# Gathers without a bound on their indices in three edge passes of a graph network

## The chip, the cores and the metric

One core of a Trainium2 chip. The metric is the device time of one execution of the whole program in microseconds. All rows below come from one execution taken by the hardware profiler. The engines are called PE (matmul), DVE (vector), ACT (activation), POOL (GpSimd) and SP (DMA issue); a "q" behind the name is the engine's sequencer, which decodes its instructions.

## The reference

Four graph layers with residuals run over 12,500 nodes of 64 features and 200,000 edges. `h` is the normed and clipped node table ahead of each layer. `src` are the edges' source nodes, `dst` their targets, sorted by `dst`.

```python
# layer 0: nine edge types, both directions, last of three weight sets, mean over a node's edges
x = x + relational(h, src, dst, edge_type_9)
# layer 1: mean, max, min and deviation of m = h[src] per dst, three scalings, a linear map, batch norm
x = x + pna(h, src, dst)
# layer 2
x = x + segment_sum(h[dst], src)
# layer 3
e = relu(h[src] + edge_attr_32 @ We.T + be)
agg = segment_sum(e, dst)
x = x + relu((h + agg) @ W1.T + b1) @ W2.T + b2
```

The layers 1 to 3 each need one row of the node table per edge: 200,000 gathered rows of 256 B.

## The kernel before

The nodes are padded to 98 tiles of 128 (`NPAD` = 12544 rows), the edges to 1568 tiles of 128 (`TILES`, `EPAD` = 200704). An edge's lane is one of the 128 partitions, and along a partition lie 1568 consecutive edges, so that sums over runs of equal nodes are made along the partition, one edge after the other, with a gate that is 0 where a new run begins.

The program is a chain of stages. First the edges are sorted by source and prepared (to about 890 us), then come `relational()`, `norm(1)`, `pna_edges()`, `pna_nodes()`, `norm(2)`, `sum_edges()`, `add_sums()`, `norm(3)`, `gine_edges()` and `gine_nodes()`. Each `norm` writes the node table to DRAM (`htab[0]`, `htab[1]`, `htab[2]`, 12544 rows of 64 fp32).

The three edge passes `pna_edges`, `sum_edges` and `gine_edges` have one frame. The edge tiles are taken in groups of four (`GRP`), four groups (`PAR`) to a loop body, 392 groups in a pass. For a group:

- DVE copies four columns of node numbers, one number per partition and tile, to `win[:, g, :]` (`sources`, lines 1394, 1684, 1808) and counts `win_ready`.
- POOL waits for `win_ready` and for the buffer `G[:, g]` to be free (`max_done`, `sum_done` or `x_done`, four groups back), and issues four indirect DMAs, each of which fetches 128 rows of the node table, the row of partition p by the number in `win[p, g, k]` (lines 1372, 1673, 1774). Each counts 16 on `gathered[g]` when its data has landed.
- In `pna_edges` ACT squares and negates the rows (lines 1382, 1384), and DVE keeps running sums and running maxima (lines 1406, 1410). In `sum_edges` DVE keeps running sums (line 1695). In `gine_edges` PE multiplies the edge attributes (line 1789), DVE adds them to the gathered rows (line 1816), ACT clips and DVE keeps running sums (line 1828).
- SP stores the four tiles of running sums to `r1`, `r2` or `r3`. One row per node, that of its last edge, is fetched from there later, by the helper `fetch` (line 1067).

Nothing holds POOL but `win_ready` and the free buffer, and both are given four groups ahead. The order of the gathers is that of POOL's queue.

An indirect DMA gets its index column as `IndirectOffsetOnAxis(win[:, g, k:k + 1], 0)`. With `bounds_check=NPAD - 1` each index is compared with 12543; a row whose index is greater is not copied, and `oob_is_err=True` makes that an error. All nodes' numbers, those of the padding too, are at most 12543 (`LAST`). All indirect DMAs of the kernel have such a bound: besides the three lines named, line 623 (`ask`), 701, 1067 (`fetch`), and 1342 and 1345 (`carry_over`).

Of the kernel before, what the change touches and what calls it, by code (L numbers as in the profile page):

```python
# [33 lines left out]
NPAD = NT * P  # L34
# [69 lines left out]
def build(nc, x3, srcL, dstL, dstprev, typeL, dstM, heads, attrT, w0, w1, b1r, gam, bet,  # L104
          weT, g1T, g1b, g2T, g2b, out):
    ctx = ExitStack()
    with ctx:
# [5 lines left out]
        def unique(name):  # L113
            names[name] = names.get(name, 0) + 1
            return f"{name}_{names[name]}"

        def sem(name):
            return ctx.enter_context(nc.semaphore(name))

        def sems(name, n):  # L120
            return [sem(f"{name}{i}") for i in range(n)]
# [4 lines left out]
        htab = [nc.dram_tensor(f"htab{i}", [NPAD, F], FP32).ap() for i in range(3)]  # L126
# [99 lines left out]
        with ExitStack() as st:  # L226
            def tmp(name, shape, dt=FP32):
                return st.enter_context(nc.sbuf_tensor(unique(name), shape, dt))
# [158 lines left out]
            win = tmp("win", [P, 2, CH], I32)  # L387
# [962 lines left out]
        def pna_edges():  # L1350

            win_ready, gathered = sem("pe_win_ready"), sems("pe_gathered", PAR)
            parts_done, sum_done, max_done = sem("pe_parts"), sem("pe_sum"), sem("pe_max")
            sent = sems("pe_sent", 2)
            with ExitStack() as st:
                def tmp(name, shape, dt=FP32):
                    return st.enter_context(nc.sbuf_tensor(unique(name), shape, dt))
                win = tmp("win", [P, PAR, GRP], I32)
                G = tmp("G", [P, PAR, GRP, 3 * F])
                Wo = tmp("Wo", [P, 2, GRP, 4 * F])  # L1360
                out_v = r1.rearrange("(p t) f -> p t f", p=P)

                with nc.Block() as block:
                    @block.gpsimd
                    def _(pool):
                        def gather(i, g):
                            n = i * PAR + g
                            pool.wait_ge(win_ready, n + 1)
                            wait(pool, max_done, (n - PAR) * GRP + GRP)
                            pool.sem_inc(pool_passed, 1)  # L1370
                            for k in range(GRP):
                                pool.indirect_dma_start(  # L1372
                                    G[:, g, k, F:2 * F], None, htab[0],
                                    bass.IndirectOffsetOnAxis(win[:, g, k:k + 1], 0),
                                    bounds_check=NPAD - 1, oob_is_err=True).then_inc(gathered[g], 16)
                        pipeline(pool, gather)

                    @block.scalar
                    def _(act):
                        def parts(i, g):  # L1380
                            act.wait_ge(gathered[g], i * (GRP * 16) + GRP * 16)
                            act.activation(G[:, g, :, 2 * F:3 * F], G[:, g, :, F:2 * F], ACT.Square  # L1382
                                           ).then_inc(parts_done, 1)
                            act.activation(G[:, g, :, 0:F], G[:, g, :, F:2 * F], ACT.Copy, scale=-1.0  # L1384
                                           ).then_inc(parts_done, 1)
                        pipeline(act, parts)

                    @block.vector
                    def _(dve):

                        dve.memset(Wo[:, 1, GRP - 1, :], 0.0).then_inc(sum_done, 1)

                        def sources(n, g):
                            dve.tensor_copy(win[:, g, :], by_dst["row"][:, bass.ds(n * GRP, GRP)]  # L1394
                                            ).then_inc(win_ready, 1)

                        def runs(i, g):
                            n, b = i * PAR + g, g % 2
                            dve.wait_ge(parts_done, n * 2 + 2)
                            wait(dve, sent[b], (i * 2 + g // 2) * 16)  # L1400
                            sources(n + PAR, g)
                            for k in range(GRP):
                                before = Wo[:, b, k - 1, :] if k else Wo[:, 1 - b, GRP - 1, :]
                                t = bass.ds(n * GRP + k, 1)
                                dve.wait_ge(sum_done, n * GRP + k + 1)
                                dve.scalar_tensor_tensor(Wo[:, b, k, 0:2 * F], before[:, 0:2 * F],  # L1406
                                                         by_dst["gate"][:, t], G[:, g, k, F:3 * F], ALU.mult, ALU.add
                                                         ).then_inc(sum_done, 1)
                                wait(dve, max_done, n * GRP + k)
                                dve.scalar_tensor_tensor(Wo[:, b, k, 2 * F:4 * F], before[:, 2 * F:4 * F],  # L1410
                                                         gate_max[:, t], G[:, g, k, 0:2 * F], ALU.add, ALU.max
                                                         ).then_inc(max_done, 1)

                        for g in range(PAR):
                            sources(g, g)
                        pipeline(dve, runs)

                    @block.sync
                    def _(sp):
                        def store(i, g):  # L1420
                            n, b = i * PAR + g, g % 2
                            sp.wait_ge(sum_done, n * GRP + GRP + 1)
                            sp.sem_inc(sp_passed, 1)
                            sp.wait_ge(max_done, n * GRP + GRP)
                            sp.sem_inc(sp_passed, 1)
                            sp.dma_start(out_v[:, bass.ds(n * GRP, GRP), :], Wo[:, b, :, :]).then_inc(sent[b], 16)
                        pipeline(sp, store)
                        for b in range(2):
                            sp.wait_ge(sent[b], ITERS * PAR // 2 * 16)
                carry_over(r1, 4 * F, Wo[:, 1, GRP - 1, :], by_dst, with_max=True)  # L1430
# [222 lines left out]
        def sum_edges():  # L1653

            win_ready, gathered, sum_done, sent = (
                sem("se_win"), sems("se_gathered", PAR), sem("se_sum"), sems("se_sent", 2))
            with ExitStack() as st:
                def tmp(name, shape, dt=FP32):
                    return st.enter_context(nc.sbuf_tensor(unique(name), shape, dt))
                win = tmp("win", [P, PAR, GRP], I32)  # L1660
                G = tmp("G", [P, PAR, GRP, F])
                Wo = tmp("Wo", [P, 2, GRP, F])
                out_v = r2.rearrange("(p t) f -> p t f", p=P)
                with nc.Block() as block:  # L1664
                    @block.gpsimd
                    def _(pool):
                        def gather(i, g):
                            n = i * PAR + g
                            pool.wait_ge(win_ready, n + 1)
                            wait(pool, sum_done, (n - PAR) * GRP + GRP + 1)  # L1670
                            pool.sem_inc(pool_passed, 1)
                            for k in range(GRP):
                                pool.indirect_dma_start(  # L1673
                                    G[:, g, k, :], None, htab[1], bass.IndirectOffsetOnAxis(win[:, g, k:k + 1], 0),
                                    bounds_check=NPAD - 1, oob_is_err=True).then_inc(gathered[g], 16)
                        pipeline(pool, gather)

                    @block.vector
# [68 lines left out]
        def gine_edges():  # L1747

            wl, win_ready, gathered, attr_in = (
                sem("ge_wl"), sem("ge_win"), sems("ge_gathered", PAR), sems("ge_attr", 2))  # L1750
            e_done, x_done, d_done, sum_done, sent = (
                sem("ge_e"), sem("ge_x"), sem("ge_d"), sem("ge_sum"), sems("ge_sent", 2))
            with ExitStack() as st:
                def tmp(name, shape, dt=FP32):
                    return st.enter_context(nc.sbuf_tensor(unique(name), shape, dt))
                win = tmp("win", [P, PAR, GRP], I32)
                G = tmp("G", [P, PAR, GRP, F])
# [5 lines left out]
                with nc.Block() as block:  # L1763
                    @block.gpsimd
                    def _(pool):
                        pool.memset(attr[EDGE_F:EDGE_F + 1, :, :], 1.0).then_inc(wl, 1)

                        def gather(i, g):
                            n = i * PAR + g
                            pool.wait_ge(win_ready, n + 1)  # L1770
                            wait(pool, x_done, n - PAR + 1)
                            pool.sem_inc(pool_passed, 1)
                            for k in range(GRP):
                                pool.indirect_dma_start(  # L1774
                                    G[:, g, k, :], None, htab[2], bass.IndirectOffsetOnAxis(win[:, g, k:k + 1], 0),
                                    bounds_check=NPAD - 1, oob_is_err=True).then_inc(gathered[g], 16)
                        pipeline(pool, gather)

                    @block.tensor
# [260 lines left out]
```

## Time and profile before

| what | value |
|---|---|
| median of 3 runs | 8127.92 us (8127.45 to 8130.5) |
| the profiled execution | 8132.09 us |
| its span in the trace | 8130.3 us |
| instructions in the trace | 69566 |
| `pna_edges`, first to last gather | 1262.1 to 3330.5 us |
| `sum_edges`, first to last gather | 3636.6 to 5698.8 us |
| gathers in the three passes | 4704 |
| POOL busy | 5915.4 us |

A row of the groups of instructions gives line, engine, operation, tiles, count, then busy time in us and the mean length of one in ns, then the engine's idle time ahead of them and what ended it. In a timeline a row is: start in us, length in us, engine, line, operation, and in brackets the idle time ahead of it with what released it. "issue" stands where the engine waited for nothing that the profile shows. The slices are 40 equal parts of the span, each digit the busy share in tenths. In a row of the stretches each engine has its busy time and in brackets its number of instructions; behind them stand the granted clock of PE as a share of full speed, the share of the DMA engines, and GB/s.

### The profile page before, as it was taken

The numbers are of one execution on the slowest core, as the hardware profiler recorded it, in microseconds if no ns is written. First come the engines' busy times: TensorE is split into PE (matmuls) and PEld (weight loads), VectorE is DVE, ScalarE is ACT, GpSimd is POOL, SyncE is SP. The second block draws the span as 40 slices with busy tenths as digits, with TensorE's granted clock in tenths as the row PEclk, the third lists the DMA queues.
The fourth block names the chain that finished last, engine by engine and source line by source line (L and its number), as shares of the span: only waits on it lengthen the run. The fifth ranks groups of instructions, "written<-read, shape, count | busy, mean of one in ns | idle before, by whom it ended". The sixth has DMA issues, their size and how long they took to land. (4 is left out here: it accounts for less than half of the span.)

```text
span 8130.3 us, 69566 instructions
## 1 busy us (share of the span) xinstructions
PE 1236.7 (15%) x5571; PEld 1007.0 (12%) x5571; DVE 3441.4 (42%) x9405; ACT 790.6 (10%) x2379; POOL 5915.4 (73%) x5920
## 2 busy tenths in 40 slices
PE   0000370000000000220000000000033333333336
PEld 0000240000000000220000000000033333333333
DVE  9985695444444444572222222222223333333332
ACT  0000371111111111110000000000000000000001
POOL 7887436777777777627777777777577777777776
PEclk9996795555555555665555555555555555555555
DMA  1011003333333333312222222222122222222221
GB/s 53 16 25 46 14 0 110 123 125 123 125 123 125 123 125 123 102 38 49 50 50 49 50 49 50 50 50 50 35 61 63 63 62 63 62 62 63 62 62 43
DMA packets 369617, 552.98 MB, mean 68 GB/s; under 512 B 119437, under 2 KB 219917, under 8 KB 367952
## 3 DMA queue, kind: packets, MB, share of 16 engines
q1 hardware_dynamic: 198162, 364.93, 12.1%
q0 software_dynamic: 171136, 186.18, 11.7%
q10 hardware_dynamic: 288, 1.57, 0.1%
q14 instruction: 26, 0.21, 0.0%
q8 instruction: 5, 0.08, 0.0%
HBM read 218.74 MB, written 330.35 MB: 68 GB/s over the span
## 5 line engine op out<-in xcount | busy, mean ns | idle before, releaser
L1673 POOL DMA_INDIRECT G<-htab,win x1568 | 1585.6, 1011 | 602.2 <-issue 475.7
L1372 POOL DMA_INDIRECT G<-htab,win x1568 | 1591.9, 1015 | 530.4 <-issue 366.8
L1774 POOL DMA_INDIRECT G<-htab,win x1568 | 1584.1, 1010 | 478.4 <-issue 449.8
L1789 PE MATMUL bank<-We,attr 33*128 33x64 f32 x3136 | 764.3, 422 | 1477.3 <-DMA attr<-attrT 1475.5
L1789 PEld LDWEIGHTS bank<-We,attr 33*128 33x128 f32 x3136 | 696.9, 325 | 1544.8 <-issue 866.1
L1816 DVE TENSOR_TENSOR D<-G,bank 128x256 f32<-128x256 f32 x392 | 165.1, 421 | 1272.2 <-DMA G<-htab,win 1267.5
L1684 DVE COPY win<-row_src 128x4 int32 (+1 forms) x396 | 70.7, 179 | 1369.2 <-DMA G<-htab,win 1369.2
L1306 PE MATMUL bank<-ident,Wo 128*128 128x128 f32 (+1 forms) x4 | 1.4, 414 | 4263.9 <-PEq L1664 2130.4
L1394 DVE COPY win<-row_dst 128x4 int32 (+1 forms) x396 | 77.2, 196 | 1128.4 <-ACT G L1384 1128.4
L1406 DVE SCALAR_TENSOR_TENSOR Wo<-Wo,gate_dst,G 128x128 f32<-128x128 f32 x1568 | 543.3, 346 | 12.5
L1410 DVE SCALAR_TENSOR_TENSOR Wo<-Wo,gate_max,G 128x128 f32<-128x128 f32 x1568 | 542.3, 346 | 0.0
L1306 PEld LDWEIGHTS bank<-ident,Wo 128*128 128x128 f32 (+1 forms) x4 | 0.5, 166 | 4264.6 <-issue 4264.6
L1695 DVE SCALAR_TENSOR_TENSOR Wo<-Wo,gate_src,G 128x64 f32<-128x64 f32 x1568 | 448.4, 286 | 179.4
L1828 DVE SCALAR_TENSOR_TENSOR Wo<-Wo,gate_dst,D 128x64 f32<-128x64 f32 x1568 | 449.4, 287 | 164.0 <-DVE Wo L1828 7.6
L1067 POOL DMA_INDIRECT R<-r,win x294 | 310.9, 1057 | 113.2 <-issue 79.8
L1799 ACT ACTIVATE D<-D 128x256 f32<-128x256 f32 x392 | 163.3, 417 | 1915.8 <-DVE D L1816 1915.8
L1382 ACT ACTIVATE G<-G 128x256 f32<-128x256 f32 x392 | 163.1, 416 | 1803.9 <-DMA G<-htab,win 1803.9
L451 DVE TENSOR_TENSOR Z<-Z 128x1024 f32<-128x1024 f32 x156 | 229.9, 1473 | 5.4
L452 DVE TENSOR_TENSOR Z<-Z 128x1024 f32<-128x1024 f32 x156 | 221.0, 1417 | 0.0
L1270 DVE TENSOR_REDUCE res<-prod 128x64 f32<-128x1152 f32 x98 | 209.4, 2136 | 0.9 <-ACT prod L1239 0.9
L1319 ACT ACTIVATE lasts<-bank 64x128 f32<-64x128 f32 (+1 forms) x3 | 0.9, 309 | 2103.7 <-PE bank L1308 2103.7
L1239 ACT ACTIVATE prod<-bank,C 128x64 f32<-128x64 f32 x882 | 191.8, 334 | 80.7 <-DVE res L1270 77.8
(314 smaller groups left out, 2950.9 us busy)
## 6 DMA issues: line engine op xcount, KB each, us to landing
r<-Wo SPq DMA_DIRECT2D x392, 512.0 KB, 2.9
r<-Wo SPq DMA_DIRECT2D x784, 128.0 KB, 1.9
G<-htab,win POOLq DMA_INDIRECT x4704, 2.5
attr<-attrT SPq DMA_DIRECT2D x392, 64.0 KB, 1.9
htab<-HY SPq DMA_DIRECT2D x6, 1568.0 KB, 5.2
type_sums<-HY SPq DMA_DIRECT2D x1, 6272.0 KB, 18.1
R<-r,win POOLq DMA_INDIRECT x294, 2.5
X<-x SPq DMA_DIRECT2D x1, 3136.0 KB, 19.8
```

The lines of the kernel that those rows point to most:

```text
L451: step(dve.tensor_tensor(outs[0], ins[0], ins[1], ALU.min))
L452: step(dve.tensor_tensor(outs[1], ins[0], ins[1], ALU.max))
L1067: pool.indirect_dma_start(R[:, q, k, :], None, table, bass.IndirectOffsetOnAxis(win[:, q, k:k + 1], 0), bounds_check=limit, oob_is_err=Tru ...
L1270: dve.tensor_reduce(res[:, k, :], prod[:, k, :, :].rearrange("p r f -> p f r"), AX.X, ALU.add).then_inc(summed, 1)
L1372: pool.indirect_dma_start(G[:, g, k, F:2 * F], None, htab[0], bass.IndirectOffsetOnAxis(win[:, g, k:k + 1], 0), bounds_check=NPAD - 1, oob ...
L1406: dve.scalar_tensor_tensor(Wo[:, b, k, 0:2 * F], before[:, 0:2 * F], by_dst["gate"][:, t], G[:, g, k, F:3 * F], ALU.mult, ALU.add).then_in ...
L1410: dve.scalar_tensor_tensor(Wo[:, b, k, 2 * F:4 * F], before[:, 2 * F:4 * F], gate_max[:, t], G[:, g, k, 0:2 * F], ALU.add, ALU.max).then_i ...
L1673: pool.indirect_dma_start(G[:, g, k, :], None, htab[1], bass.IndirectOffsetOnAxis(win[:, g, k:k + 1], 0), bounds_check=NPAD - 1, oob_is_er ...
L1695: dve.scalar_tensor_tensor(Wo[:, b, k, :], before, by_src["gate"][:, bass.ds(n * GRP + k, 1)], G[:, g, k, :], ALU.mult, ALU.add).then_inc( ...
L1774: pool.indirect_dma_start(G[:, g, k, :], None, htab[2], bass.IndirectOffsetOnAxis(win[:, g, k:k + 1], 0), bounds_check=NPAD - 1, oob_is_er ...
L1789: mm = pe.matmul(bank[b][:, k * F:k * F + F], attr[:, b, k * P:k * P + P], We[:, :], start=True, stop=True)
L1828: dve.scalar_tensor_tensor(Wo[:, b, k, :], before, by_dst["gate"][:, bass.ds(n * GRP + k, 1)], D[:, b, k, :], ALU.mult, ALU.add).then_inc( ...
```

## The change

At the three gathers of the edge passes the arguments `bounds_check=NPAD - 1, oob_is_err=True` are left out. Indices, tables, destinations, order, semaphores and waits are the same; the other indirect DMAs keep their bound.

```diff
@@ -1371,8 +1371,7 @@
                             for k in range(GRP):
                                 pool.indirect_dma_start(
                                     G[:, g, k, F:2 * F], None, htab[0],
-                                    bass.IndirectOffsetOnAxis(win[:, g, k:k + 1], 0),
-                                    bounds_check=NPAD - 1, oob_is_err=True).then_inc(gathered[g], 16)
+                                    bass.IndirectOffsetOnAxis(win[:, g, k:k + 1], 0)).then_inc(gathered[g], 16)
                         pipeline(pool, gather)
 
                     @block.scalar
@@ -1671,8 +1670,7 @@
                             pool.sem_inc(pool_passed, 1)
                             for k in range(GRP):
                                 pool.indirect_dma_start(
-                                    G[:, g, k, :], None, htab[1], bass.IndirectOffsetOnAxis(win[:, g, k:k + 1], 0),
-                                    bounds_check=NPAD - 1, oob_is_err=True).then_inc(gathered[g], 16)
+                                    G[:, g, k, :], None, htab[1], bass.IndirectOffsetOnAxis(win[:, g, k:k + 1], 0)).then_inc(gathered[g], 16)
                         pipeline(pool, gather)
 
                     @block.vector
@@ -1772,8 +1770,7 @@
                             pool.sem_inc(pool_passed, 1)
                             for k in range(GRP):
                                 pool.indirect_dma_start(
-                                    G[:, g, k, :], None, htab[2], bass.IndirectOffsetOnAxis(win[:, g, k:k + 1], 0),
-                                    bounds_check=NPAD - 1, oob_is_err=True).then_inc(gathered[g], 16)
+                                    G[:, g, k, :], None, htab[2], bass.IndirectOffsetOnAxis(win[:, g, k:k + 1], 0)).then_inc(gathered[g], 16)
                         pipeline(pool, gather)
```

## Rows read from the trace of the kernel before

**Rows 1.** The page: busy times over the span, slices of POOL

```profile
PE 1236.7 (15%) x5571; PEld 1007.0 (12%) x5571; DVE 3441.4 (42%) x9405; ACT 790.6 (10%) x2379; POOL 5915.4 (73%) x5920
...
POOL 7887436777777777627777777777577777777776
```

**Rows 2.** Table by stretches: the three edge passes

```profile
1262.00:3332.00 2070.00, 0.00 (x0) 0.00 (x0) 932.19 (x3519) 282.17 (x782) 1591.91 (x1568) 0.50 0.38 124
3636.00:5700.00 2064.00, 0.00 (x0) 0.00 (x0) 516.86 (x1955) 0.00 (x0) 1585.61 (x1568) 0.50 0.21 50
5894.00:7956.00 2062.00, 764.34 (x3136) 696.87 (x3136) 628.15 (x2342) 162.88 (x391) 1583.92 (x1568) 0.50 0.25 62
```

**Rows 3.** Groups of instructions on the page: gathers; busy, mean ns | idle

```profile
L1673 POOL DMA_INDIRECT G<-htab,win x1568 | 1585.6, 1011 | 602.2 <-issue 475.7
L1372 POOL DMA_INDIRECT G<-htab,win x1568 | 1591.9, 1015 | 530.4 <-issue 366.8
L1774 POOL DMA_INDIRECT G<-htab,win x1568 | 1584.1, 1010 | 478.4 <-issue 449.8
```

**Rows 4.** Timeline of the second pass: start us, length us, engine, line

```profile
4800.18 1.01 POOL L1673 DMA_INDIRECT G<-htab,win  x1 [0.30 <-issue]
4801.49 1.01 POOL L1673 DMA_INDIRECT G<-htab,win  x1 [0.30 <-issue]
...
4802.81 1.03 POOL L1673 DMA_INDIRECT G<-htab,win  x1 [0.30 <-issue]
```

**Rows 5.** Waits of POOL, 1400 to 3310 us: total, times, longest

```profile
POOL G L1372 <- issue: 338.2, 1110, 0.3
POOL G L1372 <- DVE win L1394: 103.0, 338, 0.3
```

**Rows 6.** Waits of DVE over the span, the three passes

```profile
DVE win L1684 <- DMA G<-htab,win: 1369.2, 392, 7.1
DVE D L1816 <- DMA G<-htab,win: 1267.5, 391, 7.4
DVE win L1394 <- ACT G L1384: 1128.4, 392, 8.0
```

**Rows 7.** Line 1673, 4803.4 to 4805.3 us: durations, first and last start

```profile
L1673 POOLq MOVE  x4: 29/29/29, 4803.5 to 4805.0; - x4
```

**Rows 8.** Groups of POOL: a comparison and the shortest operation

```profile
L658 POOL TENSOR_SCALAR up_to<-up_to 128x896 f32<-128x896 f32 x14 | 44.0, 3140 | 2.8 <-POOL up_to L653 2.8
...
L284 POOL IOTA lane_base<- 128x1 f32 x1 | 0.1, 142 | 0.1
```

**Rows 9.** Single lines: shortest/median/longest gather in ns

```profile
L1372 POOL DMA_INDIRECT G<-htab,win x1568: 1006/1010/1162, 1262.1 to 3330.5; - x196
...
L623 POOL DMA_INDIRECT R<-type_sums,win x98: 1006/1012/8295, 553.9 to 739.6; - x98
...
L1067 POOL DMA_INDIRECT R<-r,win x294: 1006/1010/6730, 3353.4 to 8107.6; - x147
```

**Rows 10.** DMA issues on the page: median us to landing

```profile
G<-htab,win POOLq DMA_INDIRECT x4704, 2.5
```

**Rows 11.** Waits of POOL over the span, before two passes

```profile
POOL G L1372 <- DVE win L1394: 162.6, 361, 52.9
...
POOL G L1673 <- DVE win L1684: 124.7, 1, 124.7
```

**Rows 12.** Timeline of the first pass: a gather beside DVE's group

```profile
1279.86 0.36 DVE L1394 COPY win<-row_dst 128x4 int32<-128x4 int32 x1 [2.11 <-ACT G L1384]
...
1280.20 0.35 DVE L1410 SCALAR_TENSOR_TENSOR Wo<-Wo,gate_max,G 128x128 f32<-128x128 f32 x1
...
1280.55 1.14 POOL L1372 DMA_INDIRECT G<-htab,win  x1 [0.30 <-DVE win L1394]
```

**Rows 13.** Timeline during the sort: gathers beside DVE

```profile
306.10 1.23 DVE L451 TENSOR_TENSOR Z<-Z 128x1024 f32<-128x1024 f32 x1
306.20 2.02 POOL L623 DMA_INDIRECT dst_rows<-dstM,win  x1 [0.30 <-issue]
```

## The prediction, made before the change was run

> **What bounds the kernel now.** Read first the page's busy times and POOL's slices [rows 1]: POOL is busy 73% of the span, DVE 42%, nobody else above 15%. From slice 6 to the end POOL stands at 7 tenths, and a queue that is back to back can look like that if every instruction is followed by a fixed pause. The table by stretches says where this is [rows 2]. The three edge passes take 2070, 2064 and 2062 us, together 6196 of the 8130.3 us, and in each POOL runs its 1568 gathers; DVE is busy for 932, 517 and 628 us there, PE at most 764 us, and the DMA engines have a share of 0.38 at most.
>
> Then the groups of instructions [rows 3]: the three gather lines have 1568 instructions each, of 1015, 1011 and 1010 ns. The timeline of POOL in the second pass shows their beat [rows 4]: a gather every 1.31 to 1.32 us, 1.01 us of it busy and 0.30 us idle, and the pause is named "issue", which is to say that nothing in the profile releases the gather. The waits of POOL within the steady part of the first pass [rows 5] agree: the longest single wait is 0.3 us, whatever name stands before it. So "DVE win" there is no true wait: it has the length of the ordinary pause. The indices and the free buffer that POOL needs are always there in time. DVE on the other hand waits 1128, 1369 and 1268 us for what the gathers bring in the three passes [rows 6]. In all three passes the path is POOL's own queue, and the time of a pass is 1568 times the distance from one gather to the next: 2064 / 1568 = 1.316 us in the second pass. A nanosecond on each of the 4704 gathers is 4.7 us of the kernel.
>
> **The change part by part.** Three call sites lose the bound. No data, buffer, semaphore, wait or order changes, and the other gathers (the page's lines 623, 701, 1067, 1342 and 1345) keep theirs. Two things can go.
>
> First, the register move. Each gather of line 1673 is accompanied by a MOVE of 29 ns on POOL's sequencer [rows 7], and the other two lines have the same; as the bound is the one operand of the call that is a constant in a register, I take these 4704 moves to be the bound being loaded. If they lay on the path they would be worth 4704 x 29 ns = 136 us. They don't: the narrow stretch shows the four MOVEs of a group from 4803.5 to 4805.0 us, so one each 0.5 us, while the gathers themselves start 1.31 us apart. The sequencer gets through a group of four in some 2.1 us and POOL needs 5.26. It runs ahead and then stands. I cost the moves at nothing; the cover is POOL's execution of the gathers before, over 3 us per group, and would be gone only if a gather took less than about 0.52 us from start to start.
>
> Second, the comparison itself: 128 indices against one number inside the execution of each gather. The trace has no gather without a bound, so this price is bounded by neighbours. From below, by streaming: POOL's own comparison (is_le, line 658) goes through 896 values per partition in 3140 ns, 3.5 ns for each column of 128 values [rows 8]. If the comparison costs only this, 4704 x 3.5 ns = 16.5 us. From above, by a whole instruction: the shortest operation on one value per partition takes 142 ns [rows 8], and a comparison woven into a gather should cost no more than an instruction of its own: 4704 x 142 ns = 668 us. The ends are a factor of 40 apart. The gather touches indices one at a time rather than as a stream (1010 ns for 128 rows is 7.9 ns a row, and it is the same for rows of every size [rows 9], so it is made of work per index and of fixed work, not of bytes), which speaks against the lowest end; but a comparison is a small part of what is done for an index, which speaks against the upper end. With nothing nearer I take the geometric middle, 22 ns, or 0.17 ns an index. Below nothing: dropping a comparison can't add work by itself, but a different form may run in another way; the loss is priced among the rivals.
>
> The sum: 4704 x 22 ns = 104 us off. All of it lies on the path as long as nobody else becomes late. The next limit is far: with a gather each 1.29 us a group takes 5.2 us, while DVE needs 932 / 392 = 2.4 us a group in the first pass. Even at 142 ns less (1.17 us) the group takes 4.7 us. Data lands 2.5 us after issue [rows 10] and POOL may be up to three groups ahead of its use, so no latency comes up either. The stores of the first pass bring the DMA share to 0.38, and it would rise by the same 2%, to 0.39. The start of each pass (POOL idle 52.9 and 124.7 us before the first gather of the first two [rows 11]) and all node stages stay.
>
> The profiled execution took 8132.09 us, its span 8130.3, so 1.8 us lie around the span; its 8132.09 - 104 = 8028. The median of the runs, 8127.92, is 4.2 us lower, and I subtract from it: 8127.9 - 104 = 8024 us.
>
> The rule that weighs against this is not in the trace but can be held beside it. The rows show 1.01 us for a gather that reads and compares 128 indices. The Trainium skill, page DMA: Bandwidth & Descriptors, section Latency and other measured facts, puts the first byte of any transfer issued by GpSimd at about 1 us and calls that the emission overhead; a plain transfer has no indices to compare. By it 128 descriptors cost the 1.01 us alone, the comparison costs nothing that shows, and the sum would be 0 instead of 104 us. No plain transfer issued by POOL is in this trace, so the two can't be told apart here.
>
> **The rivals.**
> No cost (35 in 100). The comparison is always made, against the largest number when no bound is given, or it is done while something slower is under way. Speaks for it: the shortest duration of every gather in the kernel, with rows from 32 B (eight fp32 of type_sums) to 1 KB (256 fp32 of r1), is the same 1006 ns [rows 9], as if one fixed sequence were run whatever it is given. Against: all of those have a bound, so they say nothing of its price. The MOVEs vanish, nothing else does, and the time is 8128 us, within 10. The Trainium skill, page GPSIMD Engine Reference, section When to use GPSIMD, has a pair of cores at this work, one for the read descriptors, one for the write descriptors; if the one that does not need the indices ends last, the comparison hides behind it.
>
> Slower through a new meeting with DVE (15 in 100). In the first pass most gathers take 1.01 us, but one that starts 0.7 us after DVE's copy of the indices, within the eight long DVE instructions, takes 1.14 us [rows 12]; under the heavy DVE work of the sort one takes 2.02 us [rows 13]. So DVE's work at the wrong moment of a gather costs 0.13 us. If the changed form shifts the beat so that one gather of each group starts at that moment, the first pass loses 392 x 0.13 = 51 us, and with nothing saved the time is 8179 us. The 51 us are 11 ns for each of the 4704 gathers, so it decides the sign where the comparison saves less than that; at 22 ns saved there is still a gain of 53 us. Against it: DVE's group is released by the gathers themselves, so both move together, and a mean of 1015 ns says that such meetings are rare now.
>
> A larger saving (part of my forecast's sign, some 15 of its 50 in 100): each index is handled by a branch that disappears, and 60 to 142 ns go; 282 to 668 us, down to 7460 us.
>
> The change doesn't do what it says: a bound put in by default would leave the MOVEs in the trace and the time at 8128 us; it is inside the 35.
>
> **How the numbers follow.** Forecast, the comparison costs 3.5 to 142 ns: 50 in 100, time 8024 us, its own range 7460 to 8111. No cost: 35. Slower: 15. Two tenths of a per cent, 16 us, is what a measurement of this kernel can tell from no change, and it is 3.5 ns a gather, so the cases fall on the classes as they stand: faster 0.50, same 0.35, slower 0.15. The range goes from the upper bound of the price, 7460 us, to the rival of the loss with a little above it, 8190 us. Less than 5 in 100 lies on either side.
>
> **What would show it.** Right: the MOVEs of the three lines gone, the median of a gather at about 990 ns or the pause of 0.30 us shorter, each pass 35 us shorter, DVE's waits for G shorter by the same, the other gathers still at 1010 ns. The ones with a bound, in the same trace, are the control. No cost: gathers at 1010 ns and 1.315 us apart with the MOVEs gone. Slower: a mean well above the median, and the long ones at one phase of DVE's group. Wrong in the reading of the bound: a saving per gather that is not a saving of the pass, with POOL idle on "DVE win" or "DVE Wo" for more than 0.3 us at a time.

## The result

The changed kernel takes 7848.9 us (median of 4 runs, 7847.2 to 7856.3) where the kernel before takes 8129.2 (4 runs): 0.9657 of it, with a 95% interval of 0.9640 to 0.9673. That is 280 us less, or 280.3 / 4704 = 59.6 ns for each gather that lost its bound. The forecast had the sign and the place, but its size was 104 us, 22 ns a gather.

The page of the changed kernel: number of instructions, and busy times over the span.

```profile
span 7848.0 us, 64862 instructions
...
PE 1239.4 (16%) x5571; PEld 1009.5 (13%) x5571; DVE 3430.9 (44%) x9405; ACT 789.6 (10%) x2379; POOL 5632.1 (72%) x5920
```

69566 - 64862 = 4704 instructions are gone, the register moves of [rows 7], one for each gather. POOL's busy time fell by 5915.4 - 5632.1 = 283.3 us [rows 1], and the span by 282.3. So the gain is time inside POOL's instructions, 280.7 us of it in the three gathers. The groups of instructions on the same page (busy us, mean ns | idle us):

```profile
L1672 POOL DMA_INDIRECT G<-htab,win x1568 | 1481.5, 945 | 602.1 <-issue 475.7
L1372 POOL DMA_INDIRECT G<-htab,win x1568 | 1515.3, 966 | 530.4 <-issue 330.6
L1772 POOL DMA_INDIRECT G<-htab,win x1568 | 1484.1, 946 | 478.8 <-issue 392.4
...
L1067 POOL DMA_INDIRECT R<-r,win x294 | 309.8, 1054 | 114.6 <-issue 79.5
```

Beside [rows 3]: the idle time ahead of the gathers is the same to 0.4 us in all three lines (602.2, 530.4, 478.4 before), and the busy time fell by 104, 77 and 100 us. Line 1067, which kept its bound, is where it was. Two things are to be seen. A gather without a bound is 66 ns shorter, three times the forecast; and the first pass (line 1372) got only three quarters of that. The single lines (shortest/median/longest ns) say that this is no matter of the typical gather, whose median fell from 1010 to 945 ns here as well, but of some long ones:

```profile
L1372 POOL DMA_INDIRECT G<-htab,win x1568: 940/945/1272, 1259.8 to 3251.6; - x196
...
L1672 POOL DMA_INDIRECT G<-htab,win x1568: 940/944/1005, 3558.9 to 5516.9; - x196
...
L1772 POOL DMA_INDIRECT G<-htab,win x1568: 940/944/1006, 5711.8 to 7672.9; - x196
```

The timeline of the second pass shows the new beat, 1.25 us for the 1.31 to 1.32 of [rows 4], with the same pause:

```profile
4700.99 0.94 POOL L1672 DMA_INDIRECT G<-htab,win  x1 [0.31 <-issue]
...
4702.24 0.94 POOL L1672 DMA_INDIRECT G<-htab,win  x1 [0.30 <-issue]
4703.49 0.94 POOL L1672 DMA_INDIRECT G<-htab,win  x1 [0.30 <-issue]
```

And nobody else became the bound. In the table by stretches each pass is shorter by what its gathers gave (2070, 2064 and 2062 us in [rows 2]), and POOL waits for nothing longer than its own pause (waits of POOL, 1400 to 3240 us of the first pass: total, times, longest):

```profile
1260.00:3253.00 1993.00, 0.00 (x0) 0.00 (x0) 925.54 (x3519) 282.16 (x782) 1515.07 (x1568) 0.50 0.39 129
3559.00:5518.00 1959.00, 0.00 (x0) 0.00 (x0) 515.56 (x1955) 0.00 (x0) 1481.38 (x1568) 0.50 0.21 52
5712.00:7674.00 1962.00, 764.42 (x3136) 696.85 (x3136) 625.57 (x2342) 162.84 (x391) 1483.87 (x1568) 0.50 0.26 65
```

```profile
POOL G L1372 <- issue: 304.1, 998, 0.3
POOL G L1372 <- DVE win L1393: 106.0, 348, 0.3
POOL G L1372 <- DVE Wo L1409: 31.4, 103, 0.3
```

Two questions are left for experiments: what in a bound costs 66 ns, and why the first pass keeps some 27 us of it.

### The profile page after: what moved, and what is told of

Its sections match the earlier page's. It is cut to its first block and busy times, and to the rows that moved or that the text cites. A ratio compares the mean times of both kernels' runs of the same rounds, so it can differ in the third digit from the quotient of the medians.

```text
span 7848.0 us, 64862 instructions
## 1 busy us (share of the span) xinstructions
PE 1239.4 (16%) x5571; PEld 1009.5 (13%) x5571; DVE 3430.9 (44%) x9405; ACT 789.6 (10%) x2379; POOL 5632.1 (72%) x5920
## 5 line engine op out<-in xcount | busy, mean ns | idle before, releaser
L1672 POOL DMA_INDIRECT G<-htab,win x1568 | 1481.5, 945 | 602.1 <-issue 475.7
L1372 POOL DMA_INDIRECT G<-htab,win x1568 | 1515.3, 966 | 530.4 <-issue 330.6
L1772 POOL DMA_INDIRECT G<-htab,win x1568 | 1484.1, 946 | 478.8 <-issue 392.4
L1067 POOL DMA_INDIRECT R<-r,win x294 | 309.8, 1054 | 114.6 <-issue 79.5
```

The source lines that it names most:

```text
L1067: pool.indirect_dma_start(R[:, q, k, :], None, table, bass.IndirectOffsetOnAxis(win[:, q, k:k + 1], 0), bounds_check=limit, oob_is_err=Tru ...
L1372: pool.indirect_dma_start(G[:, g, k, F:2 * F], None, htab[0], bass.IndirectOffsetOnAxis(win[:, g, k:k + 1], 0)).then_inc(gathered[g], 16)
L1672: pool.indirect_dma_start(G[:, g, k, :], None, htab[1], bass.IndirectOffsetOnAxis(win[:, g, k:k + 1], 0)).then_inc(gathered[g], 16)
L1772: pool.indirect_dma_start(G[:, g, k, :], None, htab[2], bass.IndirectOffsetOnAxis(win[:, g, k:k + 1], 0)).then_inc(gathered[g], 16)
```

## Is it the comparison, or the reporting of an error?

```diff
-                                    bounds_check=NPAD - 1, oob_is_err=True).then_inc(gathered[g], 16)
+                                    bounds_check=NPAD - 1, oob_is_err=False).then_inc(gathered[g], 16)
```

> The bound stays on the three edge passes, only oob_is_err is False instead of True (an index over the bound would be skipped silently; there is none). My theory is that the comparison itself costs the 66 ns by which a gather shortened from 1010 to 944 ns: then gathers stay at 1010 ns and the time at 8129 us within 10. The rival is that the 66 ns belong to the reporting of an error: then the gathers fall to about 944 ns and the time to 7849 us.

Measured: 8078.0 us, 50 us less than the 8128.2 of the kernel before beside it (one run of each). My theory, all for the comparison, had 8129, the rival, all for the report, 7849, so both missed. The single lines of this kernel:

```profile
L1673 POOL DMA_INDIRECT G<-htab,win x1568: 992/997/1058, 3623.8 to 5665.9; - x196
```

The median is 997 ns: of the 66 ns, 13 belong to the reporting of an error (they are paid though no index is out of bounds) and 53 to having a bound at all. The moves are still there. The busy time of the three gather lines fell by 58 us; 4704 x 13 ns would be 61, and the first pass again gave less than the others (17 us beside 20 and 22).

## Does the cost grow with the number of indices?

The prediction reasoned from 7.9 ns a row. Two kernels leave work out: in the second and third pass each gather fetches only the first 64, or 32, partitions, with the bound in the second pass and without it in the third.

```diff
-                                    G[:, g, k, :], None, htab[1], bass.IndirectOffsetOnAxis(win[:, g, k:k + 1], 0),
+                                    G[0:32, g, k, :], None, htab[1], bass.IndirectOffsetOnAxis(win[0:32, g, k:k + 1], 0),
...
-                                    G[:, g, k, :], None, htab[2], bass.IndirectOffsetOnAxis(win[:, g, k:k + 1], 0),
-                                    bounds_check=NPAD - 1, oob_is_err=True).then_inc(gathered[g], 16)
+                                    G[0:32, g, k, :], None, htab[2], bass.IndirectOffsetOnAxis(win[0:32, g, k:k + 1], 0)).then_inc(gathered[g], 16)
```

> Leaves work out: in sum_edges and gine_edges each gather fetches only partitions 0 to 63 (the buffer is zeroed once before the pass), sum_edges with the bound, gine_edges without; pna_edges as before. If the comparison costs the same for each index (66 ns / 128 = 0.52 ns), the two medians differ by 33 ns. If it is a fixed cost of the bounded form, they differ by 66 ns. If a fixed part and a part per index share it, in between. The length of either against 1010 and 944 ns gives the part per row of a whole gather: if the gather is all work per row it falls to half, 505 and 472 ns.

> As the run with 64 rows, with 32 rows a gather (work left out in the same way). Cost per index alone: the medians of the bounded and the unbounded pass differ by 16 to 17 ns. Fixed cost alone: 66 ns. With the lengths at 128 and 64 rows this gives a line: if the three lie on one, its slope is the time per row and its offset the fixed part of a gather.

Single lines, 64 rows (line 1677 with the bound, line 1781 without):

```profile
L1677 POOL DMA_INDIRECT G<-htab,win x1568: 945/952/1014, 3630.5 to 5603.9; - x196
...
L1781 POOL DMA_INDIRECT G<-htab,win x1568: 893/899/958, 5793.8 to 7683.3; - x196
```

and 32 rows:

```profile
L1677 POOL DMA_INDIRECT G<-htab,win x1568: 913/917/983, 3640.7 to 5559.8; - x196
...
L1781 POOL DMA_INDIRECT G<-htab,win x1568: 857/862/923, 5751.8 to 7583.0; - x196
```

The medians together, in ns:

| rows of a gather | with bound | without | difference |
|---|---|---|---|
| 128 | 1010 | 944 | 66 |
| 64 | 952 | 899 | 53 |
| 32 | 917 | 862 | 55 |

A quarter of the rows takes 91% of the time. From 32 to 128 rows a gather without a bound grows by 82 ns, 0.85 ns a row, so some 835 ns of its 944 don't depend on the rows; with the bound it is 93 ns, 0.97 a row, and 886 fixed. The three points don't lie quite on a line (1.1 to 1.2 ns a row below 64, 0.7 to 0.9 above), so these are means. By the two ends, the price of the bound is about 51 ns for each instruction and 15 ns, 0.12 an index, for its 128 indices. That is a mean too: the price is flat from 32 to 64 rows (55 and 53 ns) and grows only towards 128, and fewer than 32 rows were not run. Both pure theories are refuted; the fixed one is nearer. The times, 7857.9 and 7757.9 us, agree with a gather that stays the bound of its pass whatever it fetches.

## Were the register moves on the path?

> The changed kernel, with a register move of a constant put back in front of each of its 4704 gathers, into a register that nothing reads. Theory: the sequencer runs ahead of the gathers, so the moves of 29 ns are hidden and the time is that of the changed kernel, 7849 us within 8. Rival: the moves lie on the path and were part of the saving: 4704 x 29 ns = 136 us more, 7985 us.

This run can't say: the trace has no move at the three gathers, and the page begins with

```profile
span 7854.3 us, 64862 instructions
```

which is the count of the changed kernel. The moves were left out of the program when it was built, I take it because nothing reads the register, and its 7856.1 us are one more run of the changed kernel. The question was put again with work that stays:

```diff
                             for k in range(GRP):
+                                pool.sem_inc(pool_passed, 1)
+                                pool.sem_inc(pool_passed, 1)
                                 pool.indirect_dma_start(
```

> The changed kernel with two extra semaphore counts on GpSimd's sequencer ahead of each of the 4704 gathers (17 ns each in the trace of the kernel before; nothing waits for them). It puts the question that the run with moves could not, since its moves, read by nobody, were left out of the program: the instruction count of that run is that of the changed kernel. Theory: the sequencer runs ahead of the gathers, so 34 ns or more of its own work for each gather are hidden, as the 29 ns of the moves were: 7849 us within 8. Rival: sequencer work lies on the path: 4704 x 34 ns = 160 us more, 8009 us.

Here each of the two added lines is in the trace, 1568 times a pass (line 1373 alone):

```profile
L1373 POOLq EVENT_SEMAPHORE  x1568: 17/17/17, 1261.1 to 3235.7; - x196
```

and the time is 7850.3 us, ratio 0.9649 (0.9633 to 0.9665) to the kernel before, where the changed kernel has 0.9657. The idle time ahead of the gathers of the second and third pass is that of the changed kernel to 0.2 us (602.3 and 478.8). Twice 17 ns of sequencer work for each gather cost nothing that can be measured, so the 29 ns of a move, which have the same place, cost nothing either. That the move itself is free was not run by itself.

## Why the first pass keeps some of it

In the first pass the long gathers follow a pattern. The timeline of the changed kernel there:

```profile
2502.30 0.35 DVE L1405 SCALAR_TENSOR_TENSOR Wo<-Wo,gate_dst,G 128x128 f32<-128x128 f32 x1
2502.49 0.97 POOL L1372 DMA_INDIRECT G<-htab,win  x1 [0.30 <-DVE win L1393]
...
2503.77 1.01 POOL L1372 DMA_INDIRECT G<-htab,win  x1 [0.30 <-issue]
...
2505.09 0.94 POOL L1372 DMA_INDIRECT G<-htab,win  x1 [0.30 <-issue]
```

The gather that starts 0.19 us after the first of DVE's eight sums takes 0.97 us, the one that starts 1.47 us after it 1.01, the next, clear of the sums, 0.94. Is it DVE's copy of the indices, DVE's sums, or the DMA traffic? Moving the copy behind the sums shifts the sums against the gathers and leaves all work as it is:

```diff
                             wait(dve, sent[b], (i * 2 + g // 2) * 16)
-                            sources(n + PAR, g)
                             for k in range(GRP):
...
                                                          ).then_inc(max_done, 1)
+                            sources(n + PAR, g)
```

> The changed kernel with one line moved: in pna_edges DVE copies the next indices behind the eight running sums of a group instead of ahead of them. No work is left out. After the change the gathers of pna_edges have a mean of 966 ns where those of the other two passes have 945; the long ones (up to 1.07 us) start 0.30 to 0.45 us or 1.65 to 1.75 us after the copy, so at one phase of DVE's sums. Theory (a gather's length depends on its phase to DVE's sums): the sums now start about 0.2 us earlier against the gathers, all phases move, and the mean of line 1372 moves away from 966 ns, either way, between 944 (7815 us) and 1010 ns (7918 us). Rival (the long ones come from the copy of the indices, or from DMA traffic): with the copy late the first leaves a mean of about 945 and 7815 us with the long ones now near the copy, the second leaves 966 ns and 7849 us.

> The kernel before, with the same line moved in pna_edges. It has a mean of 1015 ns in that pass where the median is 1010, so little to win: if the phase of DVE's sums matters the mean can go up by as much as it may come down in the changed kernel, up to 1080 ns (+100 us, 8229 us); if only the copy matters it falls to 1010 ns (8121 us); if neither, 8129 us.

Groups of instructions of the two, line 1372 of the changed kernel with the copy last, then of the kernel before with the copy last:

```profile
L1372 POOL DMA_INDIRECT G<-htab,win x1568 | 1503.7, 959 | 530.4 <-issue 371.1 <-DVE win L1393 159.2
```

```profile
L1372 POOL DMA_INDIRECT G<-htab,win x1568 | 1607.6, 1025 | 530.3 <-issue 451.2 <-DVE win L1394 79.1
```

The same edit takes 11.6 us off the changed kernel's gathers and puts 15.7 us on those of the kernel before. The whole times follow: 7839.9 us (0.9640, 0.9624 to 0.9656, not clear of the changed kernel's interval) and 8151.1 us (1.0023, 1.0013 to 1.0032). The copy is no longer there when the sums begin, and long gathers still stand beside the sums, so the copy is not their cause. DMA traffic is not settled by this: its amount was not touched, but the stores follow the sums and so moved with them.

Then DVE's sums were shifted the other way, by useless copies ahead of them:

```diff
                             sources(n + PAR, g)
+                            dve.tensor_copy(idle[:, g, :], by_dst["row"][:, bass.ds(n * GRP, GRP)])
```

> The changed kernel with one useless copy of four numbers a partition added on DVE in pna_edges, ahead of a group's eight sums. It adds 392 x 0.17 us = 67 us of work to DVE. In the traces so far a gather of that pass is longer by 50 to 120 ns if it starts 0.10 to 0.20, 0.35 to 0.45, 0.60 to 0.70 or 1.45 to 1.50 us after the group's first sum, and by nothing at the other offsets; the changed kernel's gathers lie at 0.00 to 0.25 and 1.25 to 1.50 us. The copy starts the sums about 0.2 us later, which puts them at -0.20 to 0.05 and 1.05 to 1.30 us. Theory of the offset: the pass loses nearly all of its 35 us of excess and the time falls to 7815 to 7830 us, with more work on DVE. Rival (any DVE work beside a gather lengthens it): more excess than 35 us, 7849 to 7870 us.

> As the last, with two such copies: the sums start about 0.4 us later than in the changed kernel, the gathers lie at -0.40 to -0.15 and 0.85 to 1.10 us. Theory of the offset: the first place is clean; the second is an offset that no trace so far has shown, but the bad offsets recur every 0.26 us, the time from one sum to the next, so 0.89 to 0.97 us should be bad for the part of the gathers that falls there; between 7815 and 7840 us. Rival: more excess with each copy, over 7850 us.

Measured 7838.3 (0.9634, 0.9618 to 0.9650) and 7839.6 us (0.9637, 0.9621 to 0.9653), with a mean of 959 ns at line 1373 and 1374. Both are only slightly faster than the changed kernel, and their intervals overlap with its own. More work on DVE did not lengthen the pass, so the rival is out, but only a third of the excess went, not nearly all. The timeline with one copy more shows why:

```profile
2504.05 0.94 POOL L1373 DMA_INDIRECT G<-htab,win  x1 [0.30 <-DVE win L1394]
2504.12 0.35 DVE L1407 SCALAR_TENSOR_TENSOR Wo<-Wo,gate_dst,G 128x128 f32<-128x128 f32 x1
...
2505.29 1.05 POOL L1373 DMA_INDIRECT G<-htab,win  x1 [0.30 <-issue]
```

The first of the two long gathers is cured, as was expected of an offset of -0.07 us; the second now starts 1.17 us after the first sum, where I had counted the offset as clean, because no trace before had a gather there. The forecast for two copies rested on a shift that did not come: the first sum starts 0.22 us after the copy of the indices in the changed kernel, 0.34 us with one copy more and 0.37 with two (medians), where I had counted on 0.2 us for each copy. So its gathers lie at nearly the same offsets as with one, and 7839.6 us, though inside its range, is no test of the bad offsets near 0.9 us.

Taking every gather of the pass by its start less the start of the group's first sum gives this table, worked out from four traces (number of gathers : mean ns above 1009 with a bound, above 944 without; "-" for fewer than 3 gathers; offsets before -150 and behind 1650 ns, without excess but for a handful of gathers, are left out):

```
offset ns     before   before,     changed  changed,
                       copy last            copy more
  -150..0     8:0      -           -        202:-1
     0..50    23:1     -           37:0     85:0
    50..100   14:2     7:0         75:3     63:0
   100..150   8:96     26:101      111:102  26:110
   150..200   44:43    38:53       92:52    -
   200..300   158:3    16:10       67:6     -
   300..350   79:8     12:0        -        -
   350..400   40:121   36:108      -        -
   400..450   4:80     69:61       -        -
   450..600   8:2      85:11       4:24     -
   600..650   -        70:118      -        -
   650..700   -        20:90       -        -
   700..1100  -        11:9        3:106    10:11
  1100..1150  -        -           -        33:133
  1150..1200  -        -           -        85:97
  1200..1250  -        -           4:41     88:51
  1250..1450  45:2     8:0         108:1    144:3
  1450..1500  -        -           261:63   27:64
  1500..1650  270:0    85:1        11:18    -
```

Four kernels with different beats, with and without the bound, lie on one curve. It is a comb: from 0.10, 0.36, 0.62 and 1.11 us on a gather takes 90 to 130 ns more, then less the later it starts, and some 0.12 us behind the front of the tooth nothing, until the next one. The teeth stand 0.26 us apart, the distance at which DVE starts its sums (from 0.62 to 1.11 it is two steps, less 0.03), and the 63 ns at 1.45 to 1.50 us fit as the tail of one at 1.41, whose front no gather met. Counted from ACT's second instruction of the group instead, there is no such curve: the gathers at 0.90 to 0.95 us have 39 ns of excess in the changed kernel and 1 ns with one copy more. DMA traffic was not tested by itself, but an excess that follows the start of each sum leaves it little room.

The slope says what happens. Counted from the start of the last sum ahead of it, a gather's excess falls by 0.95 to 1.02 ns for each ns that it starts later, and offset and excess together are the same in all four traces: medians of 223, 221, 221 and 218 ns over the 1264 gathers with 10 to 170 ns of excess, nine in ten of them between 213 and 231. So the excess is a wait with a fixed end, 0.22 us after the sum's start. All 1040 gathers that start 0.10 to 0.20 us after a sum are held until then, and of the 415 that start less than 0.04 us after one, none is. Between lies a blurred front: the few that are held though they start at 0.05 to 0.09 us wait longest, up to 0.17 us. The width of the sums shows in the other two passes, whose sums are 128x64:

```profile
4110.49 1.12 DVE L1693 SCALAR_TENSOR_TENSOR Wo<-Wo,gate_src,G 128x64 f32<-128x64 f32 x3
4111.01 1.00 POOL L1672 DMA_INDIRECT G<-htab,win  x1 [0.30 <-issue]
```

There the hold ends 0.16 us after the sum's start and is at most some 62 ns. It hits 49 and 133 of the changed kernel's 1568 gathers, 2 and 4 us. And in the sort of the kernel before, 53 gathers start in the first 0.85 us of a DVE instruction of 128x1024; 50 of them are held until 1.08 to 1.12 us after its start, the 2.02 us of [rows 13] among them. From 0.16, 0.22 and 1.09 us for 64, 128 and 1024 columns I estimate that the hold lasts about 1 ns for each column.

So in the first pass each gather is 944 ns and a wait for its meeting with DVE, and the total of the waits was 9.8 us before and 35.1 after the change, which moved half of all groups onto 0.10 to 0.20 and two thirds onto 1.45 to 1.50 us. That is the missing part: 1568 x 65 ns (from 1009 to 944) are 101.9 us, less the 25.3 us by which the waits grew 76.6, and 76.6 came.

The Trainium skill, page GPSIMD Engine Reference, section Key points, has GpSimd share its SBUF interfaces with VectorE and names DVE instructions with two SBUF inputs as one cause of contention. By that rule the sums, with two inputs, lengthen a gather, and the trace agrees, with up to 170 ns. It adds that only a gather that starts in a certain stretch of the sum is held, and until when, which the section doesn't say.

## A version faster than both

The other 594 indirect DMAs lost their bound too (lines 623, 701, 1067, 1342, 1345), alone and together with either shift.

> The changed kernel with the bound also left out at all other indirect DMAs (lines 623, 701, 1067, 1342, 1345; 594 of them). Theory, 66 ns each: the 294 of line 1067 lie on the path with 19 us, the 98 of line 701 with 6, the 196 of line 623 run beside DVE's sort and give 0 to 13. So 7811 to 7830 us. Rival (what is saved there is taken up by waits for DVE or the matrices): 7849 us.

> Both: all gathers without a bound, and the copy of the indices behind the sums in pna_edges. If the two are independent, the differences of the two single runs against the changed kernel add up within 5 us.

> All indirect DMAs of the kernel without a bound, and one useless copy ahead of the sums in pna_edges. If the two are independent, the 33 us of the run with all bounds left out and what one copy gives add up: about 7790 us, the fastest of all. Rival: the gains overlap, 7815 us.

The three are at 7816.1 (0.9613, 0.9597 to 0.9629), 7806.3 (0.9601, 0.9585 to 0.9617) and 7808.2 us (0.9597, 0.9581 to 0.9613). Groups of the first, to be held against 309.8 us for the same gathers in the changed kernel:

```profile
L1065 POOL DMA_INDIRECT R<-r,win x294 | 292.6, 995 | 120.1 <-issue 79.5
```

The 294 of the helper gave 17 us of busy time, of which 5.5 came back as idle time ahead of them (114.6 to 120.1 us). All 594 together gave 33 us, inside the expected 19 to 38. The mean of a gather fell by 59 ns at the helper, by 47 at line 701 and by 91 and 20 ns at the two uses of line 623, so 66 ns each is not what every line gave. The shift adds 8 to 10 us to it, where 9 to 11 were seen without. The last of the three missed its number by 18 us, for the same reason as the run with one copy more: I had counted on nearly all of the 35 us. The two with a shift are not to be told apart; both lie clear of the changed kernel's interval.

## Why the prediction was right or wrong

- **The bound of the kernel: right.** The three passes are POOL's queue of gathers, nobody became late, and every nanosecond of a gather came through: 280.7 us less in the three lines, 282.3 us less in the span. The idle time of POOL did not change by more than 0.4 us at any of the three lines.
- **The moves: right.** 4704 are gone, at no gain; the run with sequencer work added has shown the cover. That the bound is what they loaded is borne out by their going.
- **The comparison: the step that failed.** The term of the sum was 22 ns and measured 66. Both ends of the range for it held (3.5 and 142 ns), and the whole range too, but between them I chose by a geometric middle with an argument for it, and the argument was wrong. I divided 1010 ns by 128, left room for fixed work without giving it a size, and priced the bound as "a small part of what is done for an index", which was the argument against the upper end. The rows of [rows 9] showed only that bytes don't matter; they were all of 128 rows and could not tell work per index from fixed work. Measured, 0.85 of the 7.9 ns are per row. A bound is an option of the instruction, with about 51 ns of its 66 paid once by the two ends of the table, so the whole short instruction (142 ns) was the nearer neighbour in size, not the streamed comparison (3.5 ns a column). It also has a part for which I had no term, the 13 ns of `oob_is_err`.
- **The figure of the Trainium skill: too coarse to speak.** I held against the change that a plain transfer's emission is put at about 1 us. The gather is 0.94 us without and 1.01 with its bound, and "about 1 us" holds for either. A figure of one digit can't exclude a cost of 7%. In the section on the anatomy of one DMA the same page of the Trainium skill (DMA: Bandwidth & Descriptors) has a sentence of more use: "You can emit a lot of descriptors before the incremental cost shows up". The trace agrees, with 82 ns for 96 rows more, and had I weighed it I would not have built on 7.9 ns a row.
- **No cost (35 in 100): refuted.** That every gather with a bound has the same shortest time says nothing of the time without. Whatever the bound's work is done beside, 66 ns of it are not hidden.
- **Slower through a meeting with DVE (15 in 100): the mechanism is real, its size was half.** The waits rose by 25 us where I had priced 51, in the pass and by the instructions that were named, and were far too small against the saving to decide the sign. What I gave as the offset (0.7 us after the copy) was one point of a comb, and what happens there is a wait for a fixed moment of a sum. The argument against it, that DVE's group and the gathers move together, was wrong: the group is released by a landing, whose median is 2.5 us after issue before and after, so with a shorter gather the offset changes.
- **A larger saving (15 in 100): this came,** with 66 ns a gather at the low end of its 60 to 142, and 280 us where its range began at 282. Its mechanism, a branch per index, is not what the runs show: by the two ends, only 15 of the 66 ns go with the indices.

## What to carry to other kernels

Where GpSimd's queue of indirect DMAs is the path, the options of the instruction are on it: leave out a bound that the data can't break (66 ns an instruction here; the error report alone is 13 of them), and make each instruction carry as many rows as it can, since here 32 rows took 91% of the time of 128. Before a cost is divided by a count, find rows in which the count differs; without them take the fixed reading as seriously as the other. Beside a neighbour that runs a regular chain, count each long instruction from the start of the neighbour's last one: if the excess falls as fast as the offset grows, it is a wait with a fixed end. When a queue's beat changes, its meetings with a neighbour engine change too: compare the mean with the median, and look at the offset of the long ones before giving them to the change itself.

## What the runs showed of the hardware

- An indirect DMA of 128 rows holds POOL for 944 ns without a bound, 997 with a silent one and 1010 with one that reports an error, and 0.30 us pass between two of them; with 64 rows 899 and with 32 rows 862 ns.
- A gather that starts 0.10 to 0.20 us after the start of one of DVE's 128x128 fp32 sums is held until 0.22 us after it; some that start at 0.05 to 0.09 us are held too, by up to 0.17 us. Beside 128x64 sums the hold ends at 0.16 us and is at most some 62 ns, beside the 128x1024 instructions of the sort it ends at about 1.1 us and is up to 1.0 us. A gather that starts outside these stretches takes its 944 or 1010 ns, however many sums run during it. What in the sum holds what in the gather stays open: the stretches and their ends were seen, not taken apart.
- A few single gathers of the first pass, four in the changed kernel, are longer by some 325 ns, at 1.7 us after the first sum. They weigh 1.3 us in all. Each starts 0.15 us after the seventh sum and ends as if it had been held until 0.22 us after the start of the eighth, so it looks like the same wait for two sums in a row; why these four and not their neighbours is open.
